# Ordering TensorE's products by tile shape in a ViT tower on eight cores

### What does this kernel compute?

```python
# token embedding (D = 192 channels, 7 x 7 tokens of 16 x 16 pixels)
loc  = dwconv(gelu(conv(x, pl_w, pl_b, stride=16)), pl_dw, pl_pw, pl_pwb)     # 3x3 depthwise, then 1x1
g    = gelu(conv(wavelet_packet(x), pg_w1, pg_b1))
g    = gelu(dwconv(g, pg_dw, pg_pw, pg_pwb))
glob = conv(g, pg_w2, pg_b2)                                                  # "w2"
gate = 0.5 * (tanh(alpha) + 1)
h = (1 - gate) * loc + gate * glob
h = relu(dwconv(h, f1_dw, f1_pw, f1_pwb))
h = relu(dwconv(h, f2_dw, f2_pw, f2_pwb))
h = dwconv(loc + h, f3_dw, f3_pw, f3_pwb)        # f3_pwb: the "token bias"
h = concat([cls_tok, cls, layernorm(h^T) * ln_g + ln_b])   # 51 tokens
# attention, 12 heads; the keys also serve as values
qkv = layernorm(h) @ w_qkv;  a = softmax(q k^T * scale);  h = h + (a @ k) @ w_out
# feed-forward
n = layernorm(h)
patch_out  = gelu(n[:, 6:] @ moe0_W1 + b1) @ moe0_W2 + b2
cls_out[i] = sum over the two (a, c) of GT0 row i, with top-1 gate:
             gate * (gelu(n[:, i] @ A1_W[a] + A1_b[a]) @ A2_W[c] + A2_b[c])    # the "expert sum"
h = h + concat([cls_out, patch_out])
```

### What was edited?

Six places. (1) The product that adds the token bias (`BF3`) had a one-row tile of ones; now it is a full tile, the first column of the identity matrix read 128 times, with all 128 rows of `BF3` (each holds the same bias). (2) The `TL` products of the local branch: the two half tiles first, the full tile second, and ScalarE takes the two results in that order. (3) In `w2`, the full tile P to P first, the two half-row tiles P to A second, and VectorE makes `CURP` before `CURA`. (4) The transposes of the keys: both full ones, then both 64x64 ones, in place of one by one in turn. (5) The class-token products and the expert sum have 96 weight columns (the wanted 32 are the last), so their result lies on partitions 64 to 87, from which `YC` is copied and stored. (6) The third block of expert products is issued before the transposes of the first two.

```diff
-        ONES = sb("ONES", 128)
-        GB, EU, YC = sb("GB", D), sb("EU", D), sb("YC", D, NCT)
+        GB, EU, YC = sb("GB", D), sb("EU", D), sb("YC", D)
+        FIRST_ROW = CST[:, 0:1].to_broadcast([128, 128])
...
-            sp.dma_start(out_cls, YC[:, :]).then_inc(cls_stored, 16)
+            sp.dma_start(out_cls, YC[2 * CT:2 * CT + NCT, :]).then_inc(cls_stored, 16)
...
             def loc_from_a():
                 wa, _ = weights("loc")
-                mm(in_halves(PSUM[:, LOC_BANKS[0], 0:CA]), wa[:, 0:DA], padded(TL[:, :]), False, True).then_inc(loc_done, 1)
                 for j in range(2):
                     last = mm(PSUM[DB * j:DB * (j + 1), LOC_BANKS[1], 0:CP], wa[:, DA:D], half_of(TL[:, :], j), False, True)
                 last.then_inc(loc_done, 1)
+                mm(in_halves(PSUM[:, LOC_BANKS[0], 0:CA]), wa[:, 0:DA], padded(TL[:, :]), False, True).then_inc(loc_done, 1)
...
             pe.wait_ge(g2_ready, 2)
+            p_from_p("w2", W2_BANKS, G2P[:, :], False).then_inc(w2_done, 1)
             a_from_p("w2", W2_BANKS, G2P[:, :], False).then_inc(w2_done, 1)
-            p_from_p("w2", W2_BANKS, G2P[:, :], False).then_inc(w2_done, 1)
...
             pe.wait_ge(ld_bc, 16)
+            pe.wait_ge(ld_cst, 16)
...
                 if l > 0:
-                    mm(t3[l - 1], ONES[0:1, :], BF3[0:1, :], True, False)
+                    mm(t3[l - 1], FIRST_ROW, BF3, True, False)
...
             def transpose_keys(n):
-                for i in range(NP):
-                    for k, parts in enumerate((DA, DB)):
+                for k, parts in enumerate((DA, DB)):
+                    for i in range(NP):
...
-            out_cls_rows = PSUM[0:CT, CLS_BANK, 0:D]
+            def class_product(column, rhs, start, stop):
+
+                return mm(PSUM[0:3 * CT, CLS_BANK, 0:D], CST[:, column - 2 * CT:column + CT], rhs, start, stop)
+
             for u in range(NU):
                 pe.wait_ge(h2_ready, u + 1)
-                mm(out_cls_rows, CST[:, C_CLS + u * CT:C_CLS + (u + 1) * CT], H2[:, tile_rows(u)], u == 0, False)
+                class_product(C_CLS + u * CT, H2[:, tile_rows(u)], u == 0, False)
...
             expert_hidden(1, [(a, HH, HH) for a in range(NQ)])
+            pe.wait_ge(hid_ready, 4)
+            expert_hidden(2, [(NQ, HQ * q, HQ) for q in range(NQ)])
             pe.wait_ge(hid_ready, HC)
             transpose_hidden(0, CPH * [128])
-            expert_hidden(2, [(NQ, HQ * q, HQ) for q in range(NQ)])
             transpose_hidden(1, CPH * [128])
...
-            mm(out_cls_rows, CST[:, C_SUM:C_SUM + CT], EU[:, :], False, True).then_inc(sum_done, 1)
+            class_product(C_SUM, EU[:, :], False, True).then_inc(sum_done, 1)
...
# ScalarE: local branch read in the new order
-            for j, (dst, n) in enumerate(((LMA, CA), (LMP, CP))):
-                act.wait_ge(loc_done, j + 1)
+            for n_done, (j, dst, n) in enumerate(((1, LMP, CP), (0, LMA, CA))):
+                act.wait_ge(loc_done, n_done + 1)
...
# VectorE: CURP[0] (w2_done 1, lm_ready 1) before CURA[0] (w2_done 2, lm_ready 2)
...
-            nc.vector.tensor_copy(YC[:, :], PSUM[0:NCT, CLS_BANK, 0:D]).then_inc(yc_ready, 1)
+            nc.vector.tensor_copy(YC[2 * CT:2 * CT + NCT, :], PSUM[2 * CT:2 * CT + NCT, CLS_BANK, 0:D]).then_inc(yc_ready, 1)
...
-            gp.memset(ONES[:, :], 1.0)
```

More of the change, by code:

```diff
@@ L936, in _ @@
             dve.wait_ge(lm_ready, 1)
+            nc.vector.scalar_tensor_tensor(out=CURP[0][:, :], in0=PSUM[:, W2_BANKS[1], 0:CP], scalar=TH[:, 3:4], in1=LMP[:, :],
+                                           op0=ALU.mult, op1=ALU.add).then_inc(curp_ready[0], 1)
+            dve.wait_ge(w2_done, 2)
+            dve.wait_ge(lm_ready, 2)
             nc.vector.scalar_tensor_tensor(out=padded(CURA[0][:, :]), in0=two_banks(W2_BANKS[0]), scalar=TH[:, 2:3], in1=in_halves(LMA[:, :]),
                                            op0=ALU.mult, op1=ALU.add).then_inc(cura_ready[0], 1)
[L939 to L942, removed]
             dve.wait_ge(pads, 1)
```

### Where does the old version spend its time?

The page is one execution under the profiler, slowest core; times in us unless marked ns, Lnnn a source line. Parts: engine busy times, 40 slices in busy tenths (PEclk is TensorE's granted clock), DMA queues, the critical chain, the costliest instruction groups (busy, mean ns, idle before and its releaser), DMA issues.

```text
span 76.3 us, 1430 instructions; the slowest of 8 cores (75.9 to 76.3 us)
## 1 busy us (share of the span) xinstructions
PE 69.4 (91%) x540; PEld 51.8 (68%) x540; DVE 39.2 (51%) x146; ACT 28.3 (37%) x65; POOL 12.5 (16%) x34
## 2 busy tenths in 40 slices
PE   3989989999898999999996899998979999999970
PEld 3845757798567879797875645686458943887740
DVE  1032120998909758594982689853953740440230
ACT  1602224333345065010265727776146894200000
POOL 6519068700050230000000000000600000000000
DMA  0998899999999979997999961000000000002001
GB/s 0 230 147 222 273 289 341 288 284 227 275 251 225 209 170 242 225 215 152 273 442 386 350 262 41 0 0 0 9 0 0 0 0 0 0 0 58 2 0 61
DMA packets 3772, 11.73 MB, mean 154 GB/s; under 512 B 669, under 2 KB 2709, under 8 KB 3541
## 3 DMA queue, kind: packets, MB, share of 16 engines
q1 hardware_dynamic: 3478, 11.53, 56.7%
q10 hardware_dynamic: 288, 0.12, 0.8%
HBM read 11.44 MB, written 0.22 MB: 153 GB/s over the span
## 4 chain that ended last, share of the span: by engine, by line
PE 69%; DVE 9%; DMA 9%; ACT 5%; issue 2%; SPq 2%; DVEq 0%
PE PSUM L385 62%; DMA W1K<-w1k 9%; PE PSUM L586 2%; PE PSUM L601 2%; DVE ST L963 2%; ACT L787 2%; DVE BD L1027 2%; PE PSUM L687 2%; SPq L356 1%; SPq L355 1%; DVE SD L865 1%; DVE H L1055 1%; ACT X2T L845 1%; ACT KT L795 1%; DVE MV L967 1%
## 5 line engine op out<-in xcount | busy, mean ns | idle before, releaser
L385 PE MATMUL PSUM<-WARM 128*128 128x256 f32 x38 | 11.3, 443 | 1.2 <-DVE WARM L860 1.2
L385 PEld LDWEIGHTS PSUM<-WARM 128*128 128x128 f32 x38 | 8.3, 226 | 3.5 <-DVE WARM L860 1.2
L385 PE MATMUL PSUM<-LINED,DG 128*128 128x144 f32 (+2 forms) x60 | 9.1, 303 | 0.3 <-DVE LINED L937 0.3
L385 PEld LDWEIGHTS PSUM<-LINED,DG 128*128 128x128 f32 x60 | 8.4, 189 | 0.9 <-issue 0.9
L385 PE MATMUL PSUM<-X,WE 128*128 128x196 f32 (+1 forms) x48 | 6.9, 335 | 0.0
L1157 POOL TENSOR_SCALAR_AFFINE_SELECT DG<-V 128x1024 f32<-128x1024 f32 x4 | 4.4, 1092 | 14.8 <-DVE TL L905 5.6
L385 PEld LDWEIGHTS PSUM<-X,WE 128*128 128x128 f32 (+1 forms) x48 | 5.6, 163 | 1.3 <-issue 0.8
L1202 POOL TENSOR_TENSOR H2B<-H,BC 128x192 f32<-128x192 f32 x2 | 1.2, 586 | 26.8 <-DVE H L1055 26.8
L865 DVE TENSOR_TENSOR SD<-W1K 128x192 f32<-128x192 f32 x6 | 1.9, 354 | 7.0 <-DMA W1K<-w1k 7.0
L877 DVE SCALAR_TENSOR_TENSOR OLG<-LINED,V,OLG 128x196 f32<-128x196 f32 (+2 forms) x8 | 3.2, 405 | 3.5 <-ACT LINED L737 3.5
L385 PE MATMUL PSUM<-X2T,MW 96*128 96x180 f32 x24 | 4.2, 321 | 0.5 <-ACT X2T L845 0.5
(11 more groups left out here) (159 smaller groups left out, 113.7 us busy)
## 6 DMA issues: line engine op xcount, KB each, us to landing
A<-a SPq DMA_DIRECT2D x2, 2880.0 KB, 33.5
MW<-mw SPq DMA_DIRECT2D x2, 576.0 KB, 19.8
PW<-pww SPq DMA_DIRECT2D x2, 448.0 KB, 9.2
X<-x SPq DMA_DIRECT2D x3, 196.0 KB, 5.4
W1K<-w1k SPq DMA_DIRECT2D x3, 192.0 KB, 5.4
WE<-plw SPq DMA_DIRECT2D x3, 192.0 KB, 7.6
BC<-bcw SPq DMA_DIRECT2D x1, 384.0 KB, 11.0
WQK<-wqk SPq DMA_DIRECT2D x1, 288.0 KB, 11.9
```

Of the source, the lines that this page charges most:

```text
L385: return nc.tensor.matmul(out, lhsT, rhs, start=start, stop=stop)
```

### What were the times without the change?

| what | value |
|---|---|
| time, median of 3 runs (lowest to highest) | 78.02 us (77.92 to 78.33) |
| profiled execution, its own time | 78.12 us |
| its span on the slowest core | 76.3 us (all cores 75.9 to 76.3) |
| granted TensorE clock, by core | 0.998 to 1.000 |
| PE busy / weight loads busy | 69.4 us (91%) / 51.8 us (68%) |
| DVE / ACT / POOL busy | 39.2 us (51%) / 28.3 us (37%) / 12.5 us (16%) |
| chain that ended last | PE 69%, DVE 9%, DMA 9%, ACT 5%, issue 2% |

### Faster or slower?

The kernel now needs 0.61% less time.

The changed kernel takes 77.71 us (median of 21 runs, 77.22 to 78.63); beside it, on the same chips, the kernel before takes 78.19 us (21 runs, 77.9 to 78.92). The ratio is 0.9939, 95% interval 0.9913 to 0.9965: faster by 0.61%, between 0.27 and 0.68 us. The forecast was 77.2 us from 78.02, a ratio of 0.9895; the direction is right, the size is not. Ratios, and the spreads over cores further down, go by the fast runs alone.

What follows compares the result with a forecast made beforehand. TensorE was taken to bound the kernel where the change acts (chain of waits 69% PE). Terms 0.30 + 0.19 + 0.25 + 0.05 + 0.05 = 0.84 us took 78.02 to 77.2 us, range 76.8 to 77.8.

Steps and rivals of the forecast that it cites:

- The full-tile bias in two layers: Token-bias product ahead of the depthwise load: a full tile saves 0.15 us in each of two layers, 0.30 us together.
- The keys: Key transposes: two of four shape changes go per block; the way out is ScalarE, so 0.19 us is counted.
- The experts: Expert products around the transposes to the class product and back: one excursion disappears, saving 0.25 us.
- The class products ahead of the feed-forward: Class products lose a shape change ahead of the clock-keeping products, but normalised rows set the pace soon after: 0.05 us.
- The expert sum at the end: At the end a 0.23 us change disappears, but VectorE has no idle before the YC copy: 0.05 us.
- The order of `TL` and `w2`: TL and w2 lose one change, but the part the depthwise waits for now comes last: 0; slower risk if CURA slips.

### Why the prediction had the mechanism right and the size of the time wrong

**The main cause of the gain: fewer changes of tile shape on TensorE where it sets the pace.** Changing only the order of products (the keys' transposes by shape, the third expert block ahead of the transposes) in the kernel before shortened a core's work from 64.55 to 64.09 us, measured from VectorE's first work on the third block of `W1K` to the copy of the class result. Changing only the bias tile to 128x128 shortened it to 64.28 us. And with the bias as a 64-row tile in the changed kernel, the same result from the same moving columns, the wait of 0.23 us for issue ahead of the depthwise loads returned, and the work grew from 63.75 to 64.03 us. For the bias, the rival that a one-row product is slow in itself, or that other dependences brought the gain, fell with that. For the keys and the experts no such run was made; there the same products, sorted by shape, took 0.70 us instead of 0.99 and ran as one piece. The Trainium skill, TensorEngine Tiling (Array Packing), section Key Properties, says that a change of tiling mode drains TensorE; the idle time ahead of the first load of a new shape agrees at these places (0.23 us after the one-row bias, 0.31 and 0.17 us at the keys' transposes).

**The terms, one by one** (forecast, measured on the cores):

- The full-tile bias in two layers: 0.30 us forecast, 0.28 measured with this part alone. Right, though not all of it reaches the layer: the load of the layer's depthwise weights follows that of the bias after 0.33 us instead of 0.51, but TensorE then waits 0.17 us for VectorE's last tap, and from the first bias load to the second it is 4.28 us instead of 4.43.
- The keys, read as what ScalarE's copies pass on and not as what TensorE wins: 0.19 forecast, 0.18 measured. Right: TensorE won about 0.3 us per block of transposes, and its wait for the exponentials grew from 0.34 to 0.74 us.
- The experts: 0.25 forecast, 0.29 measured with keys and experts alone. Right.
- The class products ahead of the feed-forward: 0.05 forecast, 0.03 measured.
- The expert sum at the end: 0.05 forecast, 0.06 measured up to the copy of the class result, and nothing at the end of the core. The step that failed was to take that copy for the end: from `EU` to a core's last instruction it is 4.74 or 4.86 us in both kernels, because the last `Y` sum comes as late after `EU` as before, and from it to the end it is 2.67 or 2.78 us as before.
- The order of `TL` and `w2`: 0 forecast, 0.10 won (13.16 us for the three layers before, 12.88 with the bias alone, 12.78 with both; putting the order back in the changed kernel gave 12.89). The step that failed was to look only at `CURA`, on which the depthwise waits. `CURA` did not move, but `CURP` made first let VectorE end its taps before TensorE asked for them, where TensorE had waited 0.24 us.
- Not forecast: 0.12 us lost in code that the change does not touch, VectorE's `TM` sum. It follows the class products and the copy of their result on partitions 64 to 87: with these put back it was gone (5.63 us from the first tap to `TM`, 5.75 with them). That part of the change therefore costs some 0.09 us net on a core, up to its end.

The sum of the terms was 0.84 us. The cores show 0.80 us up to the copy of the class result and 0.75 us up to their end. That the two sums lie so close is in part luck: the 0.10 us won by the order of `w2` and the 0.12 us lost at `TM`, both missing from the forecast, cancel.

**The step that failed for the time: carrying the whole of a core's gain over to the slowest of eight.** The forecast took its 0.84 us from the median time as they stood; cores got 0.75 us and the time 0.48. The time is that of the slowest core, and a core's end is the arrival of the third `W1K` block plus a stretch that is the same on most cores to 0.1 us or so. In the profiled runs that block was in use at 8.98 to 9.43 us before and at 8.55 to 10.20 us after, 0.77 us later on the slowest core, and that core's span fell only from 76.3 to 76.2 us. Over its runs the changed kernel's slowest core lay 0.78 us over its median core; the kernel before, in the runs beside the experiments, 0.55 to 0.65 us. It was not the slowest core alone: the median core ended at 75.2 us in the changed kernel and at 75.6 us in those runs of the kernel before, 0.4 us and not 0.75 apart (part of this is the time of the measurement: beside the changed kernel, where its cores' spans are not on record, the kernel before took 78.19 us, in those later runs 78.05), while in the changed kernel with the tile of ones still allocated and filled, and the same work per core, it ended at 74.9 us. The forecast had no term for the arrival, though the three runs of the kernel before that it could see already lay 0.41 us apart. Other kernels with nearly the same work per core (the changed kernel with the tile of ones kept, with the order of `TL` and `w2` put back, and with the class products put back) came out at ratios of 0.9915, 0.9917 and 0.9876, all with 0.9904, which 0.75 us would give, inside their intervals; the changed kernel at 0.9939 (0.9913 to 0.9965) lies just off it.

**What stays open.** Whether the changed program has something that delays its loads, or whether its runs drew later arrivals, was not settled: the changed kernel itself was not run again. The memory layout is not enough to explain it: with the order of `TL` and `w2` put back, or the class products put back, the layout is that of the changed kernel, and the slowest core lay only 0.58 and 0.45 us over the median one; with the order of keys and experts alone, in the old layout, it lay 0.75 us over it. That speaks for chance but does not show it. And why `TM` starts 0.11 us later was not found: the record of semaphore updates has the depthwise result that it waits for posted 1.19 us after the first tap of that group in both kernels, while `TM` starts 1.45 or 1.57 us after that tap, so it isn't the wait for the data. The class products on TensorE and the copy and store from other partitions were only undone together.

### What carries over to other kernels?

Sort TensorE's products by tile shape, and take a full tile even where most of its rows are wasted if its neighbours are full, but count only places where TensorE sets the pace, and look at the engine that becomes last next. Follow a gain to the last instruction of the core: the 0.06 us won ahead of the last copy here never reached it. When two results leave TensorE one after the other, ask of each consumer which long chain it starts: here the smaller one first, ahead of the one that TensorE waits for next, won 0.10 us. On several cores read the stretch from the last load that everything waits for, on every core; it shows hundredths of a microsecond, where the time of the slowest core needs many runs to show tenths.

### What did the runs show of the hardware that was not expected?

- A product of 64 rows waits as long for the change to a full tile as one of one row: 0.23 us of issue idle ahead of the next load in both, 0.51 to 0.52 us from load to load, against 0.33 us between full tiles. The idle time alone says little: loads of one 96*32 shape also follow each other after 0.19 us of it, while the products run on.
- Work in a fully unrolled program repeated to 0.02 us over eight cores (64.54 to 64.56 us in the kernel before), while the start of the third `SD` operations, most of which wait for the load, ranged from 7.85 to 10.20 us over the cores of the profiled runs.
- A VectorE instruction started 0.11 us later, the same on all eight cores, in programs whose class products, copy and store, all later, have the other shape and place; the cause is unknown.
